# A graph network's last layer: edge groups one by one ahead of the first node group, and biases behind both products

### What does this kernel compute?

```python
h = x
for i in range(2):
    h = relu(conv(h, i))          # conv: segment_sum(h[src] * weight, dst) @ W_rel + b_rel + h @ W_root
x = layernorm(x + conv(h, 2))
...
src_feat = x[src]
group = clip(edge_types // 10, 0, 2)
for g in range(3):
    mask = (group == g)[:, None]
    msg = msg + mask * (src_feat @ W[g] + b[g])
out = segment_sum(msg, dst)
deg = maximum(segment_sum(ones, dst), 1.0)
x = layernorm(x + relu(out / deg[:, None]))
```

### Which lines change?

In the last layer each of the first four edge groups is taken through TensorE and ScalarE whole: transposes, copy, both halves of the products, selection, scaling, store, and only then the next. The fifth group (number 4) comes behind the first node group, and group 5 behind the second. Independently, in every group of the last layer TensorE now issues the two tiles' typed products first and then their two bias products. Other layers keep their order.

```diff
@@ -183,6 +183,9 @@
 def first_halves(l):
 
     return HALVES if l == LAYERS else (range(NG), range(0))
+
+
+FIRST_EDGES = LEAD
 
 
 def lead(l):
@@ -1076,7 +1079,7 @@
                         dve.tensor_copy(share[:, :].rearrange("p (g j) -> p g j", j=NG),
                                         ps_edge_t[0][:, 0:EDGE_TILES].rearrange("p (j g) -> p g j", j=NG))
                         dve.drain().then_inc(s_share, 1)
-                    for k in range(0 if passes_edges(l) else lead(l)):
+                    for k in range(0 if passes_edges(l) else FIRST_EDGES):
                         if l < LAYERS:
                             first_edges_out(l, At(0, k, BODY))
                             if k == 1:
@@ -1116,13 +1119,17 @@
                                 continue
 
                             of = (k if b else k.plus(-1), 1 - b)
-                            graded_ahead = isinstance(m.n, int) and m.n == 0 and b == 0
                             residual(g.plus(-1))
-                            if not graded_ahead:
-                                take_grade(of[0], 1, of[1])
+                            if isinstance(m.n, int) and m.n == 0 and b == 0:
+                                for t in range(1, GRADES):
+                                    take_grade(m.plus(FIRST_EDGES), t, 0)
+                                placement(l, g.plus(1))
+                                for t in range(1, GRADES):
+                                    take_grade(m.plus(FIRST_EDGES), t, 1)
+                                continue
+                            take_grade(of[0], 1, of[1])
                             inverse_deviation(l, g.plus(-3))
-                            if not graded_ahead:
-                                take_grade(of[0], 2, of[1])
+                            take_grade(of[0], 2, of[1])
                             placement(l, g.plus(1))
                             statistics(l, g.plus(-2))
                             shift(l, g.plus(-3))
@@ -1208,12 +1215,18 @@
                     if not (isinstance(k.n, int) and k.n == 0):
                         pe.wait_ge(s_scaled, pair(k, tiles[0] // 2) - 1)
                     for j in tiles:
-                        bank = typed_bank(j)
-                        pe.matmul(bank, edge_t[:, k.slot(2), j * P:(j + 1) * P],
+                        pe.matmul(typed_bank(j), edge_t[:, k.slot(2), j * P:(j + 1) * P],
                                   typed_w[:, :, :].rearrange("p a b -> p (a b)"), start=True, stop=False)
-                        op = pe.matmul(bank, bias_ones[0:BIAS_PARTS, :], bias_parts[0:BIAS_PARTS, :],
+                    for j in tiles:
+                        op = pe.matmul(typed_bank(j), bias_ones[0:BIAS_PARTS, :], bias_parts[0:BIAS_PARTS, :],
                                        start=False, stop=True)
                     op.then_inc(s_typed_p, 1)
+
+                def whole_group(k):
+
+                    edge_transposes(LAYERS, k)
+                    for tiles in HALVES:
+                        edge_products(LAYERS, k, tiles)
 
                 def nodes(l, g):
 
@@ -1286,14 +1299,23 @@
                                               share_rows[:, :, j], ident[0:EDGE_GROUPS, 0:EDGE_GROUPS])
                         op.then_inc(s_share_t, 1)
                     edges_here = not passes_edges(l)
-                    if edges_here:
+                    if l == LAYERS:
+                        for k in range(FIRST_EDGES):
+                            whole_group(At(0, k, BODY))
+                    elif edges_here:
                         edge_transposes(l, At(0, 0, BODY))
-                    for k in range(lead(l) if edges_here else 0):
-                        edge_transposes(l, At(0, k + 1, BODY))
-                        for tiles in first_halves(l):
-                            edge_products(l, At(0, k, BODY), tiles)
+                        for k in range(lead(l)):
+                            edge_transposes(l, At(0, k + 1, BODY))
+                            edge_products(l, At(0, k, BODY), range(NG))
 
                     def step(m):
+
+                        if l == LAYERS and isinstance(m.n, int) and m.n == 0:
+                            for b in range(2):
+                                nodes(l, first_group(m).plus(b))
+                                whole_group(m.plus(FIRST_EDGES + b))
+                            edge_transposes(l, m.plus(FIRST_EDGES + 2))
+                            return
 
                         for b, tiles in enumerate(first_halves(l)):
                             g = first_group(m).plus(b)
@@ -1383,6 +1405,13 @@
                     act.dma_start(edge_groups[bass.ds(k.n, 1)].squeeze(0), edge_out[:, k.slot(4), :, :]
                                   ).then_inc(s_edge_st[k.slot(4)], 16)
 
+                def whole_group(k):
+
+                    edge_copy(LAYERS, k)
+                    for h in range(2):
+                        scale_rows(LAYERS, k, h)
+                    write_edges(LAYERS, k)
+
                 def features(l, g):
 
                     if g.outside(NGP):
@@ -1484,14 +1513,16 @@
                             load_residual(l, At(0, m, BODY))
 
                         act.wait_ge(s_share_t, 1)
-                    if not passes_edges(l):
-                        edge_copy(l, At(0, 0, BODY))
-                    for k in range(lead(l)):
-                        if not passes_edges(l):
-                            edge_copy(l, At(0, k + 1, BODY))
-                        for h in range(2):
-                            scale_rows(l, At(0, k, BODY), h)
-                        write_edges(l, At(0, k, BODY))
+                    if l == LAYERS:
+                        for k in range(FIRST_EDGES):
+                            whole_group(At(0, k, BODY))
+                    else:
+                        if l == 0:
+                            edge_copy(l, At(0, 0, BODY))
+                        for k in range(lead(l)):
+                            if l == 0:
+                                edge_copy(l, At(0, k + 1, BODY))
+                            write_edges(l, At(0, k, BODY))
 
                     def step(m):
 
@@ -1510,6 +1541,12 @@
                             if b:
                                 if l < LAYERS:
                                     write_edges(l, m.plus(lead(l)))
+                                if l == LAYERS and isinstance(m.n, int) and m.n == 0:
+                                    whole_group(m.plus(FIRST_EDGES))
+                                    edge_copy(l, m.plus(FIRST_EDGES + 1))
+                                    scale_rows(l, m.plus(FIRST_EDGES + 1), 0)
+                                    edge_copy(l, m.plus(FIRST_EDGES + 2))
+                                    continue
                                 if not passes_edges(l):
                                     edge_copy(l, m.plus(lead(l) + 1))
                             normalise(l, g.plus(-4))
```

### What did one profiled run look like?

One profiled execution on the slowest core, in us unless ns is written; L12 is line 12 of the kernel. 1 busy time (PEld: TensorE's weight loads), 2 busy tenths in 40 slices (PEclk: granted clock), 3 DMA queues, 4 the chain that ended last, 5 costly groups with the idle time before them and its releaser, 6 DMA issues.

```text
span 1443.6 us, 33519 instructions
## 1 busy us (share of the span) xinstructions
PE 1207.6 (84%) x6476; PEld 873.0 (60%) x6476; DVE 994.2 (69%) x3893; ACT 737.0 (51%) x1690; POOL 839.4 (58%) x1153
## 2 busy tenths in 40 slices
PE   0699999989759999889378888778489999999994
PEld 0588888877548888667255555556235555555554
DVE  2466666565546655545269999878516999999997
ACT  0244444322124444212058888777524777777777
POOL 5776666552177777651477767651176666666620
PEclk9999999999969999999689999999768999999995
DMA  3599999999858888999679999999435777779986
GB/s 71 174 308 306 298 305 300 336 332 343 306 165 278 277 278 278 357 357 380 227 244 342 335 335 345 343 389 353 166 83 149 212 212 209 211 216 284 289 280 208
DMA packets 290184, 392.63 MB, mean 272 GB/s; under 512 B 43158, under 2 KB 202518, under 8 KB 290090
## 3 DMA queue, kind: packets, MB, share of 16 engines
q10 hardware_dynamic: 84240, 256.17, 48.2%
q1 hardware_dynamic: 180538, 83.68, 21.9%
q0 software_dynamic: 25312, 51.78, 13.1%
HBM read 216.49 MB, written 174.97 MB: 271 GB/s over the span
## 4 chain that ended last, share of the span: by engine, by line
PE 34%; DMA 17%; DVE 16%; issue 13%; ACT 6%; POOL 4%; ACTq 3%; SPq 2%; DVEq 1%; POOLq 0%
PE ps_node L1244 9%; PE ps_node L1235 9%; PE ps_pair L1267 8%; DMA feat_t<-spill 6%; DVE ln_stats L982 6%; POOL gather_ring L640 4%; ACT kept L1454 3%; DMA win<-edge_rows 3%; DVE ps_pair L950 3%; PE ps_pair L1212 2%; DVE ln_mv L993 2%; DMA win<-plain_rows 2%; PE ps_pair L1203 2%; DVE place L915 2%; ACT rows L1454 2%
## 5 line engine op out<-in xcount | busy, mean ns | idle before, releaser
L640 POOL DMA_INDIRECT gather_ring<-h,src_ring x588 | 567.9, 966 | 224.2 <-issue 164.3
L1244 PEld LDWEIGHTS ps_node<-place,win 128*128 128x128 f32 x1764 | 291.4, 196 | 206.4 <-issue 184.1
L1244 PE MATMUL ps_node<-place,win 128*128 128x171 f32 (+1 forms) x1764 | 316.7, 316 | 52.8 <-DMA win<-plain_rows 48.2
L1400 ACT ACTIVATE next_t<-ps_node,rel_bt 128x512 f32<-128x512 f32 x294 | 199.7, 679 | 211.2 <-PE ps_node L1244 166.9
L924 DVE TENSOR_SCALAR place<-iota_row,window_node,window_weight 128x171 f32<-128x171 f32 (+1 forms) x882 | 282.7, 376 | 0.4
L963 DVE COPY rows<-ps_pair 128x512 f32<-128x512 f32 x196 | 135.5, 691 | 185.3 <-PE ps_pair L1267 180.6
L1454 ACT ACTIVATE rows<-resid,ln_shift,ln_rstd 128x128 f32<-128x128 f32 x544 | 222.6, 481 | 16.2 <-issue 16.1
L640 POOL DMA_INDIRECT gather_ring<-in_x,src_ring x196 | 188.0, 959 | 73.1 <-issue 59.7
L1235 PE MATMUL ps_node<-feat_t,root_w 128*128 128x512 f32 x348 | 186.5, 618 | 40.0 <-DMA feat_t<-spill 37.3
L1267 PE MATMUL ps_pair<-rel_w,next_t 128*128 128x128 f32 x1568 | 209.2, 277 | 3.4 <-ACT next_t L1400 3.4
L1267 PEld LDWEIGHTS ps_pair<-rel_w,next_t 128*128 128x128 f32 x1568 | 199.3, 194 | 4.1 <-ACT next_t L1400 3.5
(11 more groups left out here) (111 smaller groups left out, 1118.0 us busy)
## 6 DMA issues: line engine op xcount, KB each, us to landing
h<-rows ACTq DMA_DIRECT2D x117, 512.0 KB
win<-plain_rows SPq DMA_DIRECT2D x588, 64.0 KB
edge_rows<-edge_out ACTq DMA_DIRECT2D x98, 264.0 KB
feat_t<-in_x_t ACTq DMA_DIRECT2D x49, 512.0 KB
plain_rows<-gather_ring ACTq DMA_DIRECT2D x98, 256.0 KB
resid<-in_x ACTq DMA_DIRECT2D x49, 512.0 KB
out_x<-rows ACTq DMA_DIRECT2D x49, 512.0 KB
win<-edge_rows SPq DMA_DIRECT2D x392, 57.8 KB
```

The lines of the kernel that those rows point to most:

```text
L640: pool.indirect_dma_start(out=gather_ring[:, k.slot(4), j, 0:D], out_offset=None, in_=h_tabs[l][:, :], in_offset=bass.IndirectOffsetOnAxis ...
L1244: op = pe.matmul(bank[:, lo:hi], rows_j[:, 0:D], place_j, start=False, stop=(j == kind.count - 1))
L1400: act.activation(next_t[:, g.slot(4), :], ps_node[b][:, :], func, bias=rel_bt[:, l:l + 1]).then_inc(s_next, 1)
```

### How fast was the old version?

| | before |
|---|---|
| time, median of 3 | 1430.19 us (1429.82 to 1432.02) |
| profiled execution, its own time | 1445.55 us |
| its span | 1443.6 us |
| TensorE busy | 1207.6 us (84%) |
| VectorE busy | 994.2 us (69%) |
| ScalarE busy | 737.0 us (51%) |
| GpSimd busy | 839.4 us (58%) |
| mean granted clock of TensorE | 0.939 |

### Faster or slower?

New time over old: 1.0124, so slower.

The changed kernel took 1454.96 us in the median of four executions (1437.69 to 1457.09), the kernel before 1431.11 us (1429.82 to 1434.1, four executions): 1.0124 times as long, with a 95% interval of 1.0074 to 1.0174. The medians stand 23.9 us apart, which is 1.7%; the ratio is not formed from them and comes out smaller. The changed kernel lost far more than was forecast.

A forecast was written before the change was run, and what follows sets the result against it. VectorE was taken to bound the last layer's steady part, so only its start, set by TensorE's opening, could move. Terms of -4.2, +7.7 and -3.9 us, plus +2.5 for the clock, took 1430.2 to 1432.3 us; range 1426.5 to 1438.

The forecast's parts named there:

- Started sooner: Last layer's opening, TensorE: group 0's products no longer wait behind group 1's transposes and their 4.11 us gather wait; about -4.2 us.
- New waits: Last layer's opening: copies behind scaling and store stall TensorE 2.1 us after groups 0-2, 0.7 us before 4 and 5; +7.7 us.
- Biases behind both products: Opening, groups 0 to 5: issuing both products first saves 0.30 us per pair at half clock, perhaps 0.1 more; -3.9 us.
- The clock: Last layer's opening: new stalls make TensorE's clock rise later or fall once more; +2.5 us, an estimate.
- the danger: Strongest way to slower: stalls hold the clock at 0.50 through all six opening groups, giving 1437 us; slower overall had chance 0.38.
- about 7 us late: Delay claimed for the start of the last layer's steady part if the clock stays at 0.50 through six groups; 1437 us.

### Why was the prediction wrong?

**The main cause of the loss** is TensorE's clock. In the changed kernel the granted clock stayed at 0.50 (1.2 GHz) through nearly the whole opening of the last layer, 68 us from its first transposes at 1041.84 us to about 1110 us, since idle stretches of 1.88 us parted the edge groups. The number that shows it: with nothing changed but four extra matmuls, three in those stretches and one in the wait ahead of the first node group, the opening fell from 72.3 to 52.4 us in the traces, and the kernel from 1451.87 to 1430.91 us beside it on the same chip, 21.0 us. With only the order of groups changed the kernel took 1456.65 us, with only the biases changed 1430.40 us, against 1435.12 us for the kernel before in the same series.

**Started sooner (forecast -4.2 us): right.** Group 0's products no longer wait for group 1's gather. They began 1.86 us behind the first transposes instead of 6.10 us (1045.31 to 1051.41), 4.24 us sooner, with a new wait of 0.77 us for their own copy already counted. But 0.9 us of it are group 1's transposes, which now come behind the products instead of ahead of them.

**New waits (forecast +7.7 us): nearly right.** Copying group k+1 behind group k's scaling and store left TensorE idle for 1.88 us three times, and the bare copy for 0.69 us twice: 7.0 us. The forecast had put 2.1 us where its own rows gave 1.7 at half clock (2.8 less the 1.1 of the transposes).

**Biases behind both products (forecast -3.9 us): right in kind, somewhat small.** A pair takes 3.60 us instead of 4.01 at half clock, 0.41 us less; twelve pairs at half clock are 4.9 us. Behind the opening it buys nothing: alone, it left the stretch from the fourth node group's sum to the last at 328.9 us against 328.0, since VectorE sets the pace there (busy 19.09 of 20 us before, 18.69 after).

**The clock (forecast +2.5 us, called an estimate): this is the step that failed.** The three terms above come to -1.2 us as measured (-4.2 + 0.9 + 7.0 - 4.9). The traced openings differ by +13.1 us, so about 14.3 us lie outside them, and the clock rows show where: 0.50 to about 1110 us, where the kernel before had full clock from 1072 us on, but for some 10 us. In the timed executions the gap is larger still, 21.0 us between the changed kernel and the one with the extra matmuls. The prediction saw the danger, that the waits hold the clock down through all six groups, but gave it second place and priced it at 1437 us.

**Why 1437 us was too low.** Two things were wrong with "about 7 us late". First, the 7 us were too few even against the trace that the prediction read. A pair with its biases took 4.01 us at half clock there and 2.22 at full (1072.56 to 1074.78), 1.81 times. In the opening the kernel before worked for some 20.6 us at full clock and the changed one for some 4.1; doing those 16.5 us at half clock costs about 13 us, an estimate, of the 14.3 found. Second, they were added to the median of other executions. The profiled execution of the kernel before took 1445.55 us itself, 15 us above its median of 1430.19, and part of that lay in its opening, at half clock until 1072 us and again from 1086 to 1096. The same old order of groups, with four waits of 7.5 us in all added and the clock up at 1058 us, had an opening of 54.65 us against 59.33, so of about 47 us without them, an estimate. Another part lay ahead of the last layer, whose first transposes came at 1045.31 us there and between 1037.06 and 1048.77 us in the ten traces. Seven us on top of its own time is 1452.6 us, near the 1454.96 us measured, but that is partly luck, as the traced opening grew by 13.1 us. Both numbers, 1445.55 and 1430.19, were there to read, and the prediction did not ask what lay between them.

**What remains open.** The loss does not come in every execution. The changed kernel was above 1445 us in 16 of 26 executions (3 of 4, 4 of 10, 9 of 12), the one with extra matmuls in none of 22, and the kernel before in 5 of 71 timed ones. In one series the changed kernel's median was only 8.4 us above the kernel before (1442.43 against 1434.01 us), and the ratio, 1.0016 with an interval of 0.9975 to 1.0058, shows no loss clear of noise. The three series of experiments ran on three chips, and the extra matmuls were not tried on that one, so chance and chip are not told apart. The changed kernel's clock was at 0.50 through nearly the whole opening in all three traced executions, which took 1456.54, 1454.29 and 1452.99 us. Executions near 1433 us were not traced; that the clock rises early in them is what their mean clock suggests (0.950 at 1432.78 us, 0.925 at 1460.04) and not more. Nor is an idle stretch alone enough: with four stretches of 1.85 to 1.91 us put into the old order, the median rose by 7.1 us, about their own length. There the clock had risen before the first of them in the traced execution. Whether they would have held it down had it not risen was not tried. Nor do the traces show why it rises when it does: in the kernel before 22 us of unbroken work passed at 0.50, and in the old order with added waits 4 us.

In the traces the last layer finds the clock at 0.50, behind 16 to 17 us of idle TensorE, and it rises only behind work. With 8.3 us of work between waits of 1.88 us it stayed at 0.50 for 68 us, and the same work with the waits filled had it at 1.00 by 1055 us. The Trainium skill says in "TensorE: Matmul & The Clock Gate", under the HAM clock gate, that "the default state is throttled, and activity releases the throttle"; the traces agree on the state that it starts from and on the direction, but 22 us of unbroken work at 0.50 in the kernel before show that activity need not release it soon. The same section says that the number of slow matmuls differs from run to run of one kernel, and the mean granted clock of the kernel before, 0.934 to 0.955 over the 25 executions of one series, agrees.

### What carries over to other kernels?

A short wait on TensorE has two prices: its own length, and, while the clock is still low, the time by which it puts off the rise; the second can be more than twice the first (here about 21 us against 7.0). In a cold opening try to keep TensorE busy until the clock is up, with the next group's transposes or even with work that is thrown away, and only then care about the order. It raises the odds and does not settle the instant: in one trace here the clock came up only behind 22 us of unbroken work. And before adding an offset read in a trace to a measured median, compare the profiled execution's own time with that median: if they differ by more than the offset, as here by 15 us against 7, the trace may be of another case than the timed ones.

### What did the runs show of the hardware?

- Idle stretches of nearly one length went with opposite outcomes. At 0.50, with three waits of 1.88 us, 10.2 us apart, the clock stayed there (three traces of the changed kernel, and one with only the groups' order changed, 11.0 us apart), and with extra matmuls in them it rose behind 13 us. At 1.00, with four waits of 1.85 to 1.91 us, 6.7 us apart, it stayed up in the one trace that has them, and so it did with 1.48 us in the kernel with extra matmuls.
- Behind a wait of 1.94 us ahead of the first node group the clock fell in the kernel before (for 10 us), with ScalarE's copy put ahead of its second scaling (24 us) and with only the biases changed (3 us), but not in the old order with waits added: the same stretch, either way.
- From the first transposes of the last layer to the rise it took about 9 us (old order with waits added), 13 us (changed, with extra matmuls, twice), 23 us (changed, with the copy ahead), 25 us (only the biases changed), 27 us (before), 64 us (only the groups' order changed) and 68 us (changed, three times). In the old order the unbroken work just before the rise was 4 us (with waits added), 20 us (only the biases changed) and 22 us (before).
- A float32 product of 384 columns behind a bfloat16 bias product of depth 3 costs 0.30 us more at half clock than behind float32 work, 1.58 against 1.28 us in the chain; with two products and then two biases the pair fell from 4.01 to 3.60 us.
